# Scores of both key blocks in one run, the output product two rounds late, and the normalising by bank, in a four-layer attention and expert kernel

## The chip, the core and the metric

The kernel runs on one core of a Trainium2 chip. The metric is device time in microseconds (us) of one execution. The core's engines are TensorE (PE; its weight loads are a row of their own, PEld), VectorE (DVE), ScalarE (ACT), GpSimd (POOL) and SyncE (SP, which issues DMAs). Each runs its own list of instructions in order and waits on semaphores for the others. TensorE writes to PSUM only, which has 8 banks of 512 fp32 values in each of 128 partitions; VectorE and ScalarE read it.

## The reference

There are 64 items of 128 tokens with 128 features, and a context of 77 rows for each. Four layers follow each other, each added to the tokens:

```python
x = x + _L0_xattn_ref(ctx_1024, _layernorm(x, axis=-1), mask_BxS2_bk0, ...)   # 8 heads of 64
x = x + _L0_ffn_ref(_layernorm(x, axis=-1), ...)                              # int8 product, 128 -> 128
x = x + _L1_xattn_ref(_layernorm(x, axis=-1), ctx_1024, ...)                  # softmax over the queries
x = x + _L1_ffn_ref(_layernorm(x, axis=-1), ...)                              # one of 8 experts a token
```

The change lies in the first layer. There the queries come from the normalised tokens, and the keys and values from 205 rows: the item's 77 context rows and its 128 tokens.

```python
q = latents @ Wq
kv_input = jnp.concatenate([x, latents], axis=1)
k, v = jnp.split(kv_input @ Wkv, 2, axis=-1)
q = l2norm(q) * q_scale
k = l2norm(k) * k_scale
sim = jnp.einsum('bhid,bhjd->bhij', q, k) * SCALE
sim = jnp.where(full_mask, sim, max_neg)
attn = jax.nn.softmax(sim.astype(jnp.float32), axis=-1).astype(sim.dtype)
out = jnp.einsum('bhij,bhjd->bhid', attn, v)
out = out.transpose(0, 2, 1, 3).reshape(b, m, INNER)
return layer_norm(out @ Wo, ln_o_w, ln_o_b)
```

## The kernel before

Tokens and context stay in SBUF. The context rows are packed at a stride of 80 into blocks of 128, five blocks for eight items; an item's keys and values are one block of its own tokens and one of context, which is shared between neighbours. A round in which a new context block is made is a fresh one (five of eight). Where an item's context lies in two blocks, its context scores are made in two pieces of 64 keys (four items of eight).

The kernel is a software pipeline of rounds, j = -3 to 74, and every engine has its own list, written out round by round in `run`. Rounds 0 to 63 work on the first layer. In one round the items overlap: the query and key products are those of item j + 1, the values, flips and scores those of item j, the weighted values and the output those of item j - 1. (A flip is a transposition on TensorE.) The later layers take items in groups of four: `slot_a`, `slot_b`, `slot_c` and `quantised` hold the TensorE work of one group, a part in each round by rho = (j - 2) mod 4. From j = 64 on the expert tiles run. The pattern of rounds repeats every eight rounds, a lap; rounds are called by j below (round 42 is a rho 0 round, 43 rho 1, 44 rho 2, 45 rho 3).

TensorE's list in a round is this:

1. flips of the scaled queries and keys (L1642; banks 0 to 2, two or three blocks of four), for which it waits for `scaled`, VectorE's scaling by the inverse norm (L1373)
2. `slot_a` into bank 3, then the values of the tokens, and of the context block where it is fresh (three 512-column products each, L1449 to L1451, banks 6 and 5)
3. query and key products of item j + 1 (banks 0 to 2), the rest of the group's work, in rho 0 the ranks of the routing (L1551), which wait for VectorE's one-hot (L1089)
4. weighted values: four heads into bank 4, four into bank 3 (L1671), each row with its sum in a 65th column
5. scores of the token keys, two units into banks 6 and 5 (L1717)
6. flips of the normalised tokens of item j + 2 (L1743, bank 7), flips of the normalised output of item j - 1 (L1749, bank 3), for which it waits for VectorE (`on_done`)
7. scores of the context keys into banks 4 and 6 (L1717, or L1722 in 64-column pieces), behind the first exponential, as bank 6 is used again
8. Wo, the output product (L1765, bank 7), behind ScalarE's copy of the flipped output (L697)

VectorE begins its round with the statistics of the output of Wo (L1288, waits for `wo_done`) and centres it (L1308, `o_cent`). Then come the group's work, the sums of squares of item j + 1 (L1266, L1272), `later` (a further piece of the group's work, in rho 1 the rounding of the quantisation, L1191), the normalising of item j - 1 (reciprocal L1354, product L1356, both banks at once) and, once ScalarE (L654, L657) and GpSimd (L862 to L869) have made the inverse roots, the scaling L1373. ScalarE copies the flips, values and outputs out of PSUM, squares the products (L617) and takes the exponentials (L676), in the order unit 0, token scaling (L688), output copy, units 1, 3, 2.

The lines on the banks, and on the second scores:

```python
ps_v, ps_ot = (ps[:, 6, :], ps[:, 5, :]), ps[:, 3, :]
ps_s = (ps[:, 6, :], ps[:, 5, :], ps[:, 4, :], ps[:, 6, :])
ps_o = ps[:, 7, 2 * P:3 * P]
```

## Time and profile before

| | us |
|---|---|
| median of 3 runs (961.90 to 963.49) | 962.31 |
| profiled execution | 963.14 |
| its span, first to last instruction | 961.40 |
| PE busy in the span | 913.9 (95%) |
| PEld busy | 802.3 (83%) |
| DVE busy | 744.5 (77%) |
| ACT busy | 695.0 (72%) |
| POOL busy | 461.5 (48%) |
| one lap, rounds between 425.22 and 519.92 | 94.70 |

Busy times are those of instructions that run; waits and register work are not in them. The ends of matmuls are modelled, so a busy PE is not PE at its peak. The granted clock of TensorE is full (1.00) in the lap, and 0.99 over the span. In a row of the trace in order of time, the first number is the start from the span's begin, the second how long the group of instructions took, and the brackets at its end name the idle time before it and what ended that.

### The profile page before, as it was taken

The page shows a single profiled execution, that of the slowest core. Times are in us where ns is not written, and L with a number is a line of the kernel's source. Part 1 is how long each engine was busy: PE and PEld are TensorE (multiplying, and loading weights), DVE is VectorE, ACT ScalarE, POOL GpSimd, SP SyncE. Part 2 cuts the span into 40 slices and gives each one's busy share as a digit, 9 for nine tenths or more (in the row PEclk, how much of TensorE's full clock was granted, in tenths as well). Part 3 has the DMA queues.
Part 4 walks back from the last instruction along what each step waited for, and adds up shares of the span by engine and source line. Part 5 has one row for each costly group of instructions (what it writes and reads, how often), then busy time and mean ns, then how long its engine had stood idle before and what let it go on. Part 6 is the DMA issues. An engine that isn't in the chain of part 4 may idle for free.

```text
span 961.4 us, 30821 instructions
## 1 busy us (share of the span) xinstructions
PE 913.9 (95%) x11286; PEld 802.3 (83%) x11286; DVE 744.5 (77%) x2526; ACT 695.0 (72%) x1671; POOL 461.5 (48%) x1094
## 2 busy tenths in 40 slices
PE   6999999999999999999999999999999988878996
PEld 6788888888888888888888888888888778777996
DVE  5566788888888888888888888888889877656553
ACT  3777777777777787878787777777877756554664
POOL 5422433454545453545454545454545356754544
PEclk9999999999999999999999999999999999998998
DMA  6743000000000000000000000000000132181310
GB/s 183 203 122 62 3 2 2 3 13 3 13 2 14 4 10 5 10 6 10 5 11 8 8 7 8 8 7 8 8 8 8 27 72 69 32 143 52 97 35 20
DMA packets 45194, 31.44 MB, mean 33 GB/s; under 512 B 11556, under 2 KB 40167, under 8 KB 45047
## 3 DMA queue, kind: packets, MB, share of 16 engines
q1 hardware_dynamic: 39398, 19.93, 8.9%
q0 software_dynamic: 4320, 8.50, 2.8%
q8 instruction: 92, 1.51, 0.7%
q10 hardware_dynamic: 1328, 1.06, 0.4%
q14 instruction: 56, 0.45, 0.2%
HBM read 17.75 MB, written 12.17 MB: 31 GB/s over the span
## 4 chain that ended last, share of the span: by engine, by line
PE 67%; DVE 15%; ACT 7%; issue 3%; POOL 2%; another core or an unknown queue 1%; DMA 1%; SPq 1%; DVEq 0%; POOLq 0%; ACTq 0%
PE ps L1717 8%; PE ps L1671 8%; PE ps L1642 7%; PE ps L1765 7%; PE ps L1629 5%; PE ps L1621 5%; PE ps L1449 5%; PE ps L1451 4%; PE ps L1450 4%; DVE sumsq L1266 4%; PE ps L1722 3%; PE ps L1749 2%; ACT probs L604 2%; PE ps L1495 1%
## 5 line engine op out<-in xcount | busy, mean ns | idle before, releaser
L1373 DVE TENSOR_TENSOR qk_hat<-ps,rstd 128x512 f32<-128x512 f32 x168 | 106.3, 684 | 42.4 <-POOL rstd L869 42.4
L1266 DVE TENSOR_REDUCE sumsq<-qk_hat 128x8 f32<-128x512 f32 x168 | 107.4, 677 | 28.4 <-ACT qk_hat L617 27.8
L1671 PE MATMUL ps<-v_x,prob 128*64 128x65 f32 x2048 | 126.5, 225 | 0.9 <-ACT w_all L568 0.4
L862 POOL TENSOR_TENSOR rs_t<-rs_y 128x32 f32<-128x32 f32 x73 | 17.9, 245 | 227.9 <-ACT rs_y L657 227.9
L676 ACT ACTIVATE prob<-ps,neg_shift 128x512 f32<-128x512 f32 x128 | 88.3, 690 | 53.8 <-PE ps L1717 53.8
L1671 PE MATMUL ps<-v_c,prob 128*64 128x65 f32 x2048 | 123.2, 222 | 0.0
L1449 PE MATMUL ps<-w_hi,xc_hi 128*128 128x512 f32 x272 | 113.9, 419 | 0.8 <-POOL xc_lo L834 0.8
L1671 PEld LDWEIGHTS ps<-v_x,prob 128*64 128x64 f32 x2048 | 103.6, 138 | 13.0 <-issue 11.3
L1717 PE MATMUL ps<-qT_all,kT_all 64*128 64x128 f32 x1536 | 111.6, 285 | 2.1 <-ACT prob L676 1.1
L617 ACT ACTIVATE qk_hat<-ps 128x512 f32<-128x512 f32 x168 | 97.3, 599 | 15.2 <-PE ps L1451 5.9
L1451 PE MATMUL ps<-w_hi,xc_lo 128*128 128x512 f32 x272 | 106.8, 393 | 0.0
L1450 PE MATMUL ps<-w_lo,xc_hi 128*128 128x512 f32 x272 | 106.3, 391 | 0.0
L1717 PEld LDWEIGHTS ps<-qT_all,kT_all 64*128 64x128 f32 x1536 | 93.2, 187 | 13.2 <-ACT prob L676 8.0
L1671 PEld LDWEIGHTS ps<-v_c,prob 128*64 128x64 f32 x2048 | 103.6, 138 | 0.0
L781 POOL DMA_INDIRECT out_dram<-prob,x_res x71 | 71.6, 1009 | 59.7 <-DVE prob L942 31.7
L1642 PE MATMUL ps<-ident,qk_hat 128*128 128x128 f32 x672 | 85.4, 275 | 0.5 <-DVE qk_hat L1373 0.5
L676 ACT ACTIVATE prob<-ps,mask_now 128x512 f32<-128x512 f32 x128 | 82.3, 707 | 0.3 <-PE ps L1722 0.2
L791 POOL DMA_INDIRECT sorted_rows<-stage,idx x64 | 70.6, 1102 | 16.4 <-issue 15.1
L1642 PEld LDWEIGHTS ps<-ident,qk_hat 128*128 128x128 f32 x672 | 76.7, 143 | 1.0 <-DVE qk_hat L1373 1.0
L1629 PE MATMUL ps<-w_all,kT_all 128*128 x568 | 76.9, 280 | 0.0
L1765 PE MATMUL ps<-wo_sb,o_t 128*128 128x128 f32 x512 | 74.1, 288 | 0.9 <-ACT o_t L697 0.7
L1765 PEld LDWEIGHTS ps<-wo_sb,o_t 128*128 128x128 f32 x512 | 61.9, 191 | 12.4 <-ACT o_t L697 8.0
(245 smaller groups left out, 2269.6 us busy)
## 6 DMA issues: line engine op xcount, KB each, us to landing
x_res<-sorted_rows SPq DMA_DIRECT2D x71, 65.5 KB
w_all<-in_L_ffn_W_dram SPq DMA_DIRECT2D x16, 256.0 KB, 5.8
sorted_rows<-fill SPq DMA_DIRECT2D x8, 327.5 KB
out_dram<-prob,x_res POOLq DMA_INDIRECT x71
sorted_rows<-stage,idx POOLq DMA_INDIRECT x64
ctx_res<-in_ctx_dram SPq DMA_DIRECT2D x8, 115.5 KB
x_res<-in_x_dram SPq DMA_DIRECT2D x1, 768.0 KB
sorted_rows<-fill SPq DMA_DIRECT2D x1, 524.0 KB, 5.6
```

Of the source, the lines that this page charges most:

```text
L617: nc.scalar.activation(sq[:, n * INNER:(n + 1) * INNER], ps_qk[:, n, :], ACT.Square).then_inc(sq_done, 1 if n == 0 or fresh(pos + 1) else 2)
L676: nc.scalar.activation(prob[:, n // 2, n % 2 * INNER:(n % 2 + 1) * INNER], ps_s[n], ACT.Exp, bias=(mask_now[:, par:par + 1] if n > 1 else ...
L1266: nc.vector.reduce_sum(sumsq[:, n * H:(n + 1) * H], sq[:, n * INNER:(n + 1) * INNER].rearrange("p (h d) -> p h d", d=DH), AX).then_inc(ss_ ...
L1373: nc.vector.tensor_tensor(qk_hat[:, n * INNER:(n + 1) * INNER].rearrange("p (h d) -> p h d", d=DH), ps_qk[:, n, :].rearrange("p (h d) -> p ...
L1449: nc.tensor.matmul(dst, tok_hi, w_hi[:, w:w + INNER], start=True, stop=False)
L1450: nc.tensor.matmul(dst, tok_hi, w_lo[:, w:w + INNER], start=False, stop=False)
L1451: return nc.tensor.matmul(dst, tok_lo, w_hi[:, w:w + INNER], start=False, stop=True)
L1629: last = nc.tensor.matmul(ps_y[k % 2], h_t[(k - 2) % 4][:, c, :], flat(w2_all[:, bass.ds(e, 1), c * P:(c + 1) * P]), start=c == 0, stop=c ...
L1642: last = nc.tensor.transpose(ps_qk[:, n, t * P:(t + 1) * P], qk_hat[:, n * INNER + t * P:n * INNER + (t + 1) * P], ident[:, :])
L1671: last = nc.tensor.matmul(dst[half:half + DH, :], prob[:, kt, col + half:col + half + DH], v, start=kt == 0, stop=kt == 1)
L1717: last = nc.tensor.matmul(ps_s[2 * kt + half][:, cols], keys, q_t[rows, cols], start=True, stop=True)
L1765: last = nc.tensor.matmul(ps_o, o_t[:, t * P:(t + 1) * P], wo_sb[:, t, :], start=t == 0, stop=t == PAIRS - 1)
```

## The change

Both scores now stand one behind the other, into four banks of their own, 6, 5, 4 and 3. Banks 4 and 3 hold the weighted values of item j - 1, so the second scores wait for `on_done`, the end of its normalising. VectorE therefore normalises by bank, the heads of bank 4 first, in two halves, and does it ahead of `later`, not behind it. The inverse of the sums of the second attention (L1184 before) goes ahead of the sums of squares. Where the context scores are in pieces of 64 keys, the token scores are too.

The output flips go behind the scores, into bank 6, after the first exponential. Wo of item j - 2 stands in the next round, between the flips of queries and token keys and those of a fresh context block, and writes bank 5. The token flips of item j + 2 go from behind the scores to behind `slot_a`. The token values come next, then queries and token keys, and only then the values of a fresh context block (bank 5, behind `o_cent`) and its keys. `slot_b` always comes behind the products, save for the routing. ScalarE's list follows: token scaling ahead of the values' copy, the copy of the routing's logits ahead of the key copies, exponentials 0, 1, output copy, 3, 2.

TensorE from round 46's first scores to the work ahead of round 47's value products, before (`qk_hat` are scaled queries and keys, `o_n` the normalised output, `xc_hat` normalised tokens):

```order
L1717 MATMUL ps<-qT_all,kT_all 128x128 x8
L1743 MATMUL ps<-ident,xc_hat 128x128 x2
L1749 MATMUL ps<-ident,o_n 128x128 x4
L1722 MATMUL ps<-qT_all,kT_all 64x128 x16
L1765 MATMUL ps<-wo_sb,o_t 128x128 x4
L1642 MATMUL ps<-ident,qk_hat 128x128 x8
L1495 MATMUL ps<-tb_t,ke_t 77x128 x4
```

and now:

```order
L1791 MATMUL ps<-qT_all,kT_all 64x128 x32
L1815 MATMUL ps<-ident,o_n 128x128 x4
L1670 MATMUL ps<-ident,qk_hat 128x128 x8
L1710 MATMUL ps<-wo_sb,o_t 128x128 x4
L1525 MATMUL ps<-tb_t,ke_t 77x128 x4
L1680 MATMUL ps<-ident,xc_hat 128x128 x2
```

The scores are one block, the token flips have left the stretch, and Wo stands behind eight flips rather than ahead of them.

VectorE from the sums of squares to the scaling in a rho 1 round, before (`sinv` is the inverse of the second attention's sums, `rden` that of the first's, `q_round` the quantised tokens):

```order
L1266 TENSOR_REDUCE sumsq<-qk_hat 128x8 [waits sq_done] x3
L1272 TENSOR_SCALAR var_in<-sumsq 128x24 [waits ss_raw]
L1184 RECIPROCAL sinv<-ssum 77x4 [waits m_pr_done]
L1188 RECIPROCAL q_inv<-q_step 128x4 [waits m_step_done]
L1191 TENSOR_SCALAR q_round<-t_a,q_inv 128x128 [waits m_inv_done]
L1191 TENSOR_SCALAR q_round<-t_a,q_inv 128x128 x3
L1354 RECIPROCAL rden<-ps 128x8 [waits pv_done]
L1356 TENSOR_TENSOR o_n<-ps,rden 128x512 [waits rl_done]
L1373 TENSOR_TENSOR qk_hat<-ps,rstd 128x512 [waits rs_ready]
```

and now, where the pair L1380 and L1382 stands twice, once for each bank:

```order
L1223 RECIPROCAL sinv<-ssum 77x4 [waits m_pr_done]
L1290 TENSOR_REDUCE sumsq<-qk_hat 128x8 [waits sq_done] x3
L1296 TENSOR_SCALAR var_in<-sumsq 128x24 [waits ss_raw]
L1380 RECIPROCAL rden<-ps 128x4 [waits pv_done]
L1382 TENSOR_TENSOR o_n<-ps,rden 128x256 [waits rl_done]
...
L1206 RECIPROCAL q_inv<-q_step 128x4 [waits m_step_done]
L1209 TENSOR_SCALAR q_round<-t_a,q_inv 128x128 [waits m_inv_done]
...
L1402 TENSOR_TENSOR qk_hat<-ps,rstd 128x512 [waits rs_ready]
```

The normalising has moved ahead of the rounding, in two halves, and the inverse of the sums ahead of the sums of squares.

The diff, cut to its core:

```diff
-        ps_v, ps_ot = (ps[:, 6, :], ps[:, 5, :]), ps[:, 3, :]
-        ps_s = (ps[:, 6, :], ps[:, 5, :], ps[:, 4, :], ps[:, 6, :])
+        ps_v = (ps[:, 6, :], ps[:, 5, :])
+        ps_s = (ps[:, 6, :], ps[:, 5, :], ps[:, 4, :], ps[:, 3, :])
...
+        def ps_ot(j, inside):
+            return ps[:, 6 if has(j, inside) else 3, :]
+        def ps_o(j, inside):
+            return ps[:, 5, 0:P] if has(j, inside) else ps[:, 7, 2 * P:3 * P]
...
+                if inside or j >= 0:
+                    scaled_tokens()
                 if has(j, inside):
-                    for kt in (0, 1) if fresh(pos) else (0,):
-                        act.wait_ge(v_done, 2 * j + kt + 1)
-                        to = v_c[:, HOME[FRESH[pos % LAP]] % 4, :, 0:DH] if kt == 1 else v_x[:, par, :, 0:DH]
-                        nc.scalar.activation(to, ps_v[kt].rearrange("p (h d) -> p h d", d=DH),
-                                             ACT.Copy).then_inc(v_copied, 1 if fresh(pos) else 2)
+                    values(0)
...
+                if has(j + 1, inside):
+                    squares((0, 1))
+                if has(j, inside) and fresh(pos):
+                    values(1)
+                if has(j + 1, inside):
+                    if fresh(pos + 1):
+                        squares((2,))
...
+                    exps((1,))
+                if not inside and j in (-3, -1):
                     scaled_tokens()
                 if has(j - 1, inside) and not tail(j, inside):
                     outputs_copied()
                 if has(j, inside):
-                    exps((1, 3, 2))
+                    exps((3, 2))
...
                 if has(j - 1, inside):
-                    dve.wait_ge(pv_done, j)
-                    four = [P, 2, H // 2, DH]
-                    nc.vector.reciprocal(rden[:, :, :], ps_pv[:, :, :, DH]).then_inc(rl_done, 1)
-                    dve.wait_ge(rl_done, j)
-                    nc.vector.tensor_tensor(o_n[:, :].rearrange("p (b h d) -> p b h d", b=2, d=DH), ps_pv[:, :, :, 0:DH],
-                                            rden[:, :, :].unsqueeze(3).to_broadcast(four), ALU.mult).then_inc(on_done, 1)
+                    four = [P, H // 2, DH]
+                    for n, b in enumerate((1, 0)):
+                        dve.wait_ge(pv_done, 2 * j - 1 + n)
+                        nc.vector.reciprocal(rden[:, b, :], ps_pv[:, b, :, DH]).then_inc(rl_done, 1)
+                        dve.wait_ge(rl_done, 2 * j - 1 + n)
+                        last = nc.vector.tensor_tensor(o_n[:, b * (INNER // 2):(b + 1) * (INNER // 2)].rearrange("p (h d) -> p h d", d=DH),
+                                                       ps_pv[:, b, :, 0:DH], rden[:, b, :].unsqueeze(2).to_broadcast(four), ALU.mult)
+                    last.then_inc(on_done, 1)
+                if not tail(j, inside):
+                    later(j, par, rho, g, inside)
...
             def seven_free(j, inside):
-                if has(j - 2, inside):
+                pe.wait_ge(xct_sb, B if not has(j + 2, inside) else j + 3)
+                if not has(j, inside) and has(j - 2, inside):
                     pe.wait_ge(o_cent, j - 1)
-                elif has(j + 1, inside):
-                    pe.wait_ge(xct_sb, j + 2)
...
             def slot_a(j, rho, g, inside):
+                if has(j - 1, inside):
+                    pe.wait_ge(exp_done, 4 * j - 1)
...
-                        for t in range(PAIRS):
-                            last = nc.tensor.transpose(ps_qk[:, n, t * P:(t + 1) * P],
-                                                       qk_hat[:, n * INNER + t * P:n * INNER + (t + 1) * P], ident[:, :])
-                        last.then_inc(qkT_done, 1 if n == 0 or fresh(pos) else 2)
+                    flipped(0)
+                    flipped(1)
+                if has(j - 2, inside):
+                    pe.wait_ge(ot_done, j - 1)
+                    if has(j, inside):
+                        pe.wait_ge(exp_done, 4 * j - 2)
+                    else:
+                        pe.wait_ge(xct_sb, B)
+                        pe.wait_ge(o_cent, j - 2)
+                    for t in range(PAIRS):
+                        last = nc.tensor.matmul(ps_o(j, inside), o_t[:, t * P:(t + 1) * P], wo_sb[:, t, :],
+                                                start=t == 0, stop=t == PAIRS - 1)
+                    last.then_inc(wo_done, 1)
+                if has(j, inside) and fresh(pos):
+                    flipped(2)
                 slot_a(j, rho, g, inside)
                 if tail(j, inside):
                     tile(tile_no(j, 0))
+                if (inside or j >= 0) and has(j + 2, inside):
+                    tokens_flipped()
                 if has(j, inside):
-                    if inside or j > 0:
-                        pe.wait_ge(exp_done, 4 * j)
-                    for kt in (0, 1) if fresh(pos) else (0,):
-                        if not inside and j == 0 and kt == 1:
-                            pe.wait_ge(setup_v, SETUP_V)
-                        last = product(ps_v[kt], xc_hi[:, par, kt, :], xc_lo[:, par, kt, :], 2 * INNER)
-                        last.then_inc(v_done, 1 if fresh(pos) else 2)
-                slot_behind = rho != 0 and (inside or j >= E - AHEAD) and has(j + 1, inside)
-                if not slot_behind:
+                    values(0)
...
+                    queries_or_keys(0)
+                    queries_or_keys(1)
+                if has(j, inside) and fresh(pos):
+                    if has(j - 2, inside):
+                        pe.wait_ge(o_cent, j - 1)
+                    if not inside and j == 0:
+                        pe.wait_ge(setup_v, SETUP_V)
+                    values(1)
+                if has(j + 1, inside) and fresh(pos + 1):
+                    queries_or_keys(2)
...
+                    same = halves(pos)[0] == halves(pos)[1]
                     for t in range(PAIRS):
                         cols = slice(t * P, (t + 1) * P)
                         for half in (0, 1):
                             rows = slice(half * DH, (half + 1) * DH)
-                            if kt == 0 or halves(pos)[0] == halves(pos)[1]:
+                            if same:
                                 keys = k_t[rows, 0 if kt == 0 else kept(halves(pos)[0]), cols]
                                 last = nc.tensor.matmul(ps_s[2 * kt + half][:, cols], keys, q_t[rows, cols],
                                                         start=True, stop=True)
                             else:
                                 for key, n in zip((0, DH), halves(pos)):
-                                    keys = k_t[rows, kept(n), t * P + key:t * P + key + DH]
+                                    keys = k_t[rows, 0 if kt == 0 else kept(n), t * P + key:t * P + key + DH]
                                     last = nc.tensor.matmul(ps_s[2 * kt + half][key:key + DH, cols], keys, q_t[rows, cols],
                                                             start=True, stop=True)
...
+                    if has(j - 2, inside) and not fresh(pos):
+                        pe.wait_ge(o_cent, j - 1)
                     scores(0)
+                if has(j - 1, inside):
+                    pe.wait_ge(on_done, j)
+                elif has(j, inside):
+                    pe.wait_ge(s["w_copied"], 6)
+                if has(j, inside):
+                    scores(1)
+                if has(j - 1, inside):
+                    if has(j, inside):
+                        pe.wait_ge(exp_done, 4 * j + 1)
+                    for t in range(PAIRS):
+                        last = nc.tensor.transpose(ps_ot(j, inside)[:, t * P:(t + 1) * P], o_n[:, t * P:(t + 1) * P], ident[:, :])
+                    last.then_inc(onT_done, 1)
                 seven_emptied(j, rho, g, inside)
-                if has(j + 2, inside):
-                    pe.wait_ge(hat_ready, j + 3)
-                    if has(j - 2, inside):
-                        pe.wait_ge(o_cent, j - 1)
-                    for n in (0, 1) if fresh(pos + 2) else (0,):
-                        last = nc.tensor.transpose(ps_xc[:, n * P:(n + 1) * P], xc_hat[:, par, n, :], ident[:, :])
-                    last.then_inc(xcT_done, 1)
-                if has(j - 1, inside):
-                    pe.wait_ge(on_done, j)
-                    for t in range(PAIRS):
-                        last = nc.tensor.transpose(ps_ot[:, t * P:(t + 1) * P], o_n[:, t * P:(t + 1) * P], ident[:, :])
-                    last.then_inc(onT_done, 1)
-                if has(j, inside):
-                    pe.wait_ge(exp_done, 4 * j + 1)
-                    if halves(pos)[0] != halves(pos)[1]:
-                        pe.sem_inc(s["fence_t"], 1)
-                    scores(1)
-                if has(j - 1, inside):
-                    pe.wait_ge(ot_done, j)
-                    if not has(j + 2, inside) and has(j - 2, inside):
-                        pe.wait_ge(o_cent, j - 1)
-                    if has(j + 2, inside):
-                        pe.wait_ge(xct_sb, j + 3)
-                    for t in range(PAIRS):
-                        last = nc.tensor.matmul(ps_o, o_t[:, t * P:(t + 1) * P], wo_sb[:, t, :],
-                                                start=t == 0, stop=t == PAIRS - 1)
-                    last.then_inc(wo_done, 1)
```

## Rows read from the trace of the kernel before

**Rows 1.** One lap: us, busy us of PE, PEld, DVE, ACT, POOL, clock, DMA.
```profile
425.22:519.92 94.70, 93.45 (x1245) 80.47 (x1244) 80.72 (x272) 73.25 (x160) 45.91 (x118) 1.00 0.03 8
```

**Rows 2.** TensorE's weight loads, rounds 42 and 43: start, us, operation, count, idle before.
```profile
518.87 0.97 PEld L1717 LDWEIGHTS ps<-qT_all,kT_all 64*128 64x128 f32 x16
519.97 0.20 PEld L1743 LDWEIGHTS ps<-ident,xc_hat 128*128 128x128 f32 x2
...
521.99 0.97 PEld L1765 LDWEIGHTS ps<-wo_sb,o_t 128*128 128x128 f32 x8 [0.22 <-ACT o_t L697]
522.88 1.34 PEld L1642 LDWEIGHTS ps<-ident,qk_hat 128*128 128x128 f32 x12
...
531.60 0.97 PEld L1717 LDWEIGHTS ps<-qT_all,kT_all 64*128 64x128 f32 x16
...
533.28 0.42 PEld L1749 LDWEIGHTS ps<-ident,o_n 128*128 128x128 f32 x4 [0.45 <-DVE o_n L1356]
...
535.79 1.34 PEld L1642 LDWEIGHTS ps<-ident,qk_hat 128*128 128x128 f32 x12
```

**Rows 3.** TensorE's matmuls, the two forms of a score block.
```profile
509.76 1.10 PE L1722 MATMUL ps<-qT_all,kT_all 64*64 64x128 f32 x32
...
518.88 1.16 PE L1717 MATMUL ps<-qT_all,kT_all 64*128 64x128 f32 x16
```

**Rows 4.** TensorE's weight loads, rounds 41 and 42.
```profile
507.73 0.97 PEld L1717 LDWEIGHTS ps<-qT_all,kT_all 64*128 64x128 f32 x16
...
511.74 0.91 PEld L1642 LDWEIGHTS ps<-ident,qk_hat 128*128 128x128 f32 x8
...
516.15 0.10 PEld L1551 LDWEIGHTS ps<-onehot,upper 128*128 128x128 bf16 x1 [0.26 <-DVE onehot L1089]
```

**Rows 5.** TensorE's weight loads, rounds 38 and 39.
```profile
469.23 0.10 PEld L1551 LDWEIGHTS ps<-onehot,upper 128*128 128x128 bf16 x1 [0.83 <-DVE onehot L1089]
...
475.97 0.91 PEld L1642 LDWEIGHTS ps<-ident,qk_hat 128*128 128x128 f32 x8
...
483.57 0.97 PEld L1717 LDWEIGHTS ps<-qT_all,kT_all 64*128 64x128 f32 x16
...
487.87 1.34 PEld L1642 LDWEIGHTS ps<-ident,qk_hat 128*128 128x128 f32 x12
```

**Rows 6.** TensorE's weight loads, the flips of rounds 45 and 46.
```profile
547.54 0.91 PEld L1642 LDWEIGHTS ps<-ident,qk_hat 128*128 128x128 f32 x8
...
558.54 1.34 PEld L1642 LDWEIGHTS ps<-ident,qk_hat 128*128 128x128 f32 x12
```

**Rows 7.** VectorE in round 45: start, us, operation, count, idle before.
```profile
548.06 0.30 DVE L1288 BATCH_NORM_STATS2 o<-ps 128x6 f32<-128x128 f32 x1
...
554.84 0.20 DVE L1354 RECIPROCAL rden<-ps 128x8 f32<-128x8 f32 x1
555.07 0.69 DVE L1356 TENSOR_TENSOR o_n<-ps,rden 128x512 f32<-128x512 f32 x1
556.95 1.89 DVE L1373 TENSOR_TENSOR qk_hat<-ps,rstd 128x512 f32<-128x512 f32 x3 [1.19 <-POOL rstd L869]
```

**Rows 8.** VectorE in rounds 41 and 42.
```profile
508.95 1.29 DVE L1373 TENSOR_TENSOR qk_hat<-ps,rstd 128x512 f32<-128x512 f32 x2 [0.16 <-POOL rstd L869]
...
512.57 0.30 DVE L1288 BATCH_NORM_STATS2 o<-ps 128x6 f32<-128x128 f32 x1
...
515.79 0.19 DVE L1089 TENSOR_TENSOR onehot<-cand,cmax 128x32 bf16<-128x32 f32 x1
```

**Rows 9.** VectorE in rounds 38 and 39.
```profile
473.33 1.29 DVE L1373 TENSOR_TENSOR qk_hat<-ps,rstd 128x512 f32<-128x512 f32 x2 [0.32 <-POOL rstd L869]
...
477.11 0.28 DVE L1288 BATCH_NORM_STATS2 o<-ps 128x6 f32<-128x128 f32 x1
...
483.18 0.18 DVE L1272 TENSOR_SCALAR var_in<-sumsq 128x24 f32<-128x24 f32 x1
```

**Rows 10.** ScalarE's first exponential of a round.
```profile
520.07 0.69 ACT L676 ACTIVATE prob<-ps,neg_shift 128x512 f32<-128x512 f32 x1 [0.73 <-PE ps L1717]
```

103 lines of the change are left out of this document (65 added, 38 removed).

## The prediction

> **What bounds the kernel now.** I read the engines' busy time over one lap first, then TensorE's weight loads in order of time at the end of a round, then VectorE in the same rounds. Over the lap 425.22 to 519.92, eight rounds in 94.70 us, TensorE's matmuls are busy for 93.45, VectorE for 80.72, ScalarE for 73.25, and the granted clock is 1.00 [rows 1]. So the kernel is bound by TensorE, with VectorE not far behind. The reader is to see in the next view that a busy row is not a full one: the weight loads are busy for only 80.47 of the same 94.70, and the stretch from the first scores to the next flips (518.87 to 522.88) shows where the rest goes [rows 2]. Sixteen score matmuls take 1.10 until the next block's load starts, though their own pace is (1.16 - 0.285)/15 = 0.058, which puts the last start at 0.875: each such block ends with 0.225 of draining [rows 2, 3]. Round 43 has a further wait of 0.45 for the normalised output [rows 2], round 38 one of 0.83 for the one-hot of the routing [rows 5].
>
> The Trainium skill ("Trainium Kernel Development and Optimization", Performance Expectations) says that matmul busy time says little on the distance to the roofline, since matmuls are pipelined, and that the share of weight-load time is the better one. By the matmul row only 1.25 a lap could be won; by the loads up to 14. The trace agrees with it: the 0.225 drains lie inside matmul time.
>
> **TensorE alone.** Call T the first score load of a round and F the first load of the next flips. Before, T to F is 4.01 both with second scores in 128-column form (518.87 to 522.88) [rows 2] and in 64-column form (507.73 to 511.74) [rows 4]. In it the two token flips (0.16, of two blocks) and Wo (0.89, 521.99 to 522.88) are only moved [rows 2]. What stays is both halves of the scores and the four output flips. As one run of 32 matmuls, the last starts after 31 x 0.058 = 1.81; with one drain of 0.225 and four flips of 0.109 (1.34 for twelve, 0.14 the last [rows 2]), 0.44, that is 2.47. Saved: 4.01 - 0.16 - 0.89 - 2.47 = 0.49. In the 64-column form, now used for both halves, the pace is (1.10 - 0.275)/31 = 0.0266 [rows 3]: 63 x 0.0266 + 0.225 + 0.44 = 2.34, saved 0.62. Four rounds of eight have each form: 4 x 0.49 + 4 x 0.62 = 4.4 a lap.
>
> The Trainium skill ("TensorE: Matmul & The Clock Gate", LDWEIGHTS) has a load's time go with its columns, so that 32 loads of 64 would take what 16 of 128 take. By that the second form would save 0.49 too, 0.5 a lap less. The two paces above say otherwise, and I go by them.
>
> Waits that go: round 43's T to F is 4.19 (531.60 to 535.79) with one token flip, 3.96 without its wait, so 0.23 [rows 2]; round 39's is 4.30 (483.57 to 487.87), so 0.29 [rows 5]. Both are waits for the output normalised after VectorE's later work of the group; that work now comes behind it. The one-hot wait, 0.80 beyond the load's usual gap, is in the round whose second values (three matmuls of 0.23, 0.69) now stand ahead of it: gone. Together 1.3 a lap. TensorE alone would take 94.7 - 4.4 - 1.3 = 89.0 a lap.
>
> **VectorE, where the change adds a wait.** Its round begins with the statistics of Wo's output (L1288). Before, Wo ended ahead of the flips and nothing waited. Now two blocks of flips (0.87) and Wo (0.89) come first, and a matmul's result stands about 0.2 behind its load: VectorE can't begin before F + 1.96. Queued behind it are all its work of the round, then the sums of squares, the root on ScalarE and GpSimd, the scaled queries, and for those the next flips wait. Round 45 shows the price. From L1288 at 548.06 to the first scaling at 556.95 it is 8.89, with a wait for the root of 1.19 [rows 7]; one scaling is 0.69. So F to F is at least 1.96 + 8.89 + 0.69 + 0.05 = 11.6, where TensorE alone would take 11.00 (547.54 to 558.54 [rows 6]) - 0.49 = 10.5: 1.1 lost. Before, VectorE began at F + 0.52, so this never showed.
>
> Round 42: VectorE is free 2.93 after the first scaled query (508.95 + 0.69 to 512.57) and gives the one-hot 3.41 later, at 515.98 [rows 8]. With flips some 0.15 behind the scaling, that is F + 6.2; TensorE reaches L1551 at F + 5.46 (before 516.15 - 511.74 = 4.41 [rows 4], now with Wo and the token flips, 1.05, ahead): 0.75 lost there, and about 0.15 at the flips, since the sums start late. Round 39: VectorE is free 3.09 after the scaling (473.33 + 0.69 to 477.11), its sums end 6.2 later, 0.1 behind 483.18 [rows 9], at F + 9.1. Then the two halves of the normalising. The whole costs 0.23 + 0.69 = 0.92 [rows 7]; two halves cost between 0.92 and 1.84, and I take 1.3, since a reciprocal of 0.2 is paid twice and most of the 0.69 goes with the elements. Output ready at F + 10.45; TensorE wants the second scores, which write over the banks it is read from, at F + 7.60 + 0.89 + 0.16 + 0.93 = 9.6 [rows 5]: 0.85 lost. Round 43 is like it, but TensorE's round is longer: I take 0.2, and 0.2 for rounds 38 and 41, where the two engines come out level. Sum 1.1 + 0.9 + 0.85 + 0.4 = 3.2 a lap.
>
> Bounds of this unknown: below, no such wait (0), as the view of TensorE shows them nowhere now; above, the whole 0.72 a round that is won (5.7/8), if every round were as round 45. I take 3.2, the three rounds worked out.
>
> Covered at no cost: the first exponential, 0.69 [rows 10], for which the output flips wait, lies beside the second scores (0.93); if ScalarE came late, each 0.1 would cost 6 us in 63 rounds. Wo's copy follows the second exponential and is done just as Wo's turn comes, 0.87 after the flips begin. On ScalarE the logits' copy now stands ahead of the key copies and waits for a product behind Wo; the keys are then copied by about F + 3.3, and the product that writes over them comes at F + 4.5. Token scaling moves from between the exponentials to ahead of the values' copy, in time that ScalarE has (21 of 94.7). The second values have 1.4 of query and key products ahead of them while VectorE centres the old output (bank 5).
>
> **Sum.** A lap gets 5.7 - 3.2 = 2.5 shorter. Rounds 10 to 63 are 6.75 laps: 16.9. The nine rounds before have little group work, so VectorE isn't late: 9 x 0.55 = 5.0. Load phase and expert tail are as before. 22 off the profiled execution's 963.1 (span 961.4, 1.7 around it) is 941; the median shown, 962.3, is 0.8 lower. I forecast 941.
>
> **Rivals.** (A) VectorE is never late: 5.7 a lap, 38 + 5 = 43 off, 919. For it: VectorE has 14 of 94.7 idle in a lap, and early rounds aren't bound by it. Against: round 45's chain. Chance 0.11. (B) Drains don't go: a change of matmul shape costs its drain wherever it stands, and only what the matmul row shows idle is won, 1.25 a lap: 8 + 1, 953. For it: of the four shape changes of a round two stay. Against: inside one shape no drain is seen. Chance 0.13. (C) Slower: the wait of the second scores for the normalised output, in every round. Before, other work of 0.6 stood between; now it is two halves behind the last sum. The wait is (end of sums - T) + 1.3 - 0.93. It decides once it passes 0.72 on average, that is, sums ending 0.35 after T. Round 45's end 0.5 to 0.6 after it by the above; if all were so, 0.95 - 0.72 = 0.23 lost a round, 63 x 0.23 = 14, 976. Against: round 39's sums end 0.3 ahead of T now [rows 5, 9]. Chance 0.13. (D) What is won and what is newly waited for cancel, or the stretch is hidden by VectorE anyway: 959 to 965. Chance 0.07. The change does what it says, as the order shows.
>
> **Numbers.** Forecast 0.56, own range 930 to 950. The range reaches down into A (926) and up through B (958), leaving C, most of D and the far part of A: about 0.2. A measurement tells some 0.2% (2 us) from none: faster 0.81, same 0.05, slower 0.14.
>
> **What would show it.** T to F without waits near 3.5 in place of 4.01, score loads as one block; round 45 near 11.6 with TensorE waiting for the normalised output or the scaled queries; round 38 without a one-hot wait, round 42 with one; laps near 92.2. Wrong, if the laps are as before, if drains stand between the two scores, or if waits for the normalised output stand in all eight rounds.

## The result, and the profile after

The changed kernel takes 947.0 us (median of ten runs, 941.9 to 949.7) beside 963.4 for the kernel before: a ratio of 0.9822, 95% interval 0.9798 to 0.9846, so 1.5 to 2.0% less time. Run again later, with three variants beside it, it came to 0.9859 (0.983 to 0.9888). The forecast was 941.

The profiled execution has a span of 949.5, with a mean granted clock of 0.986; its time, 951.2, lies above all ten. First, where its time went. The windows of the kernel before: start to the first flip of round 10, rounds 10 to 58, rounds 59 to 62, and the rest; the columns are those of [rows 1].

```profile
0.00:133.29 133.29, 122.55 (x1478) 105.40 (x1479) 88.50 (x252) 94.08 (x188) 50.80 (x180) 0.99 0.39 103
133.29:712.30 579.01, 571.80 (x7607) 492.59 (x7606) 491.50 (x1653) 447.52 (x977) 278.24 (x717) 1.00 0.02 7
712.30:760.77 48.47, 47.02 (x641) 40.16 (x640) 41.75 (x151) 36.55 (x80) 21.11 (x53) 1.00 0.03 8
760.77:961.40 200.63, 172.53 (x1567) 164.13 (x1565) 122.73 (x473) 116.83 (x429) 111.38 (x144) 0.96 0.28 65
```

The same four stretches of the changed kernel, and its lap of rounds 38 to 45, which answers to [rows 1]:

```profile
0.00:128.55 128.55, 117.88 (x1551) 103.36 (x1551) 88.65 (x267) 90.63 (x187) 49.53 (x180) 0.99 0.41 107
128.55:693.04 564.49, 555.81 (x7988) 486.30 (x7989) 493.15 (x1752) 442.71 (x977) 272.23 (x718) 1.00 0.03 8
693.04:742.53 49.49, 45.73 (x687) 39.51 (x687) 44.16 (x160) 36.84 (x80) 21.08 (x54) 1.00 0.03 8
742.53:949.50 206.97, 177.20 (x1572) 169.06 (x1572) 122.77 (x478) 116.58 (x430) 110.75 (x144) 0.94 0.27 63
...
451.18:543.49 92.31, 90.95 (x1309) 79.58 (x1310) 80.85 (x289) 72.49 (x161) 45.40 (x118) 1.00 0.03 8
```

The reader is to subtract line by line: 4.7 won before round 10, 14.5 in rounds 10 to 58, then 1.0 lost in rounds 59 to 62 and 6.3 behind them. Of the first and the last, 0.89 is only moved: the Wo that stood just ahead of a round's first flip now stands behind it (743.46 to 744.35 in round 63), so one Wo leaves the first window and enters the last. Without it, 3.9 is won before round 10 and 5.4 lost at the end. The lap went from 94.7 to 92.3, where 92.2 was forecast.

TensorE's weight loads of the changed kernel at the ends of rounds 38, 40, 42 and 43 (start, us, operation, count, idle before), which answer to [rows 2, 4, 5]:

```profile
457.16 0.10 PEld L1581 LDWEIGHTS ps<-onehot,upper 128*128 128x128 bf16 x1 [0.28 <-DVE onehot L1111]
459.88 1.74 PEld L1791 LDWEIGHTS ps<-qT_all,kT_all 64*64 64x64 f32 x64
461.79 0.42 PEld L1815 LDWEIGHTS ps<-ident,o_n 128*128 128x128 f32 x4 [0.17 <-ACT prob L708]
462.18 0.91 PEld L1670 LDWEIGHTS ps<-ident,qk_hat 128*128 128x128 f32 x8
...
483.33 1.86 PEld L1786 LDWEIGHTS ps<-qT_all,kT_all 64*128 64x128 f32 x32
...
485.71 0.91 PEld L1670 LDWEIGHTS ps<-ident,qk_hat 128*128 128x128 f32 x8
...
505.30 1.90 PEld L1786 LDWEIGHTS ps<-qT_all,kT_all 64*128 64x128 f32 x32
...
508.06 0.95 PEld L1670 LDWEIGHTS ps<-ident,qk_hat 128*128 128x128 f32 x8 [0.32 <-issue]
...
517.84 1.74 PEld L1791 LDWEIGHTS ps<-qT_all,kT_all 64*64 64x64 f32 x64
...
520.37 0.95 PEld L1670 LDWEIGHTS ps<-ident,qk_hat 128*128 128x128 f32 x8 [0.20 <-issue]
```

The scores are one block of 32 or 64 loads. From its first load to the next flips it is 2.30 in the 64-column form without a wait (459.88 to 462.18), and 2.38 in the other in round 40 (483.33 to 485.71); round 42 has 0.32 more idle ahead of the flips, round 43 has 0.20. The one-hot wait of round 38, 0.83 in [rows 5], is 0.28.

Round 45, which the forecast singled out: first TensorE's loads, then VectorE's, as in [rows 6, 7].

```profile
531.57 0.91 PEld L1670 LDWEIGHTS ps<-ident,qk_hat 128*128 128x128 f32 x8
...
539.70 0.97 PEld L1786 LDWEIGHTS ps<-qT_all,kT_all 64*128 64x128 f32 x16
541.66 0.97 PEld L1786 LDWEIGHTS ps<-qT_all,kT_all 64*128 64x128 f32 x16 [1.00 <-DVE o_n L1382]
...
543.49 0.95 PEld L1670 LDWEIGHTS ps<-ident,qk_hat 128*128 128x128 f32 x8 [0.32 <-issue]
```

```profile
533.79 0.30 DVE L1312 BATCH_NORM_STATS2 o<-ps 128x6 f32<-128x128 f32 x1 [0.90 <-PE ps L1710]
...
540.43 0.17 DVE L1380 RECIPROCAL rden<-ps 128x4 f32<-128x4 f32 x1
...
541.19 0.42 DVE L1382 TENSOR_TENSOR o_n<-ps,rden 128x256 f32<-128x256 f32 x1
542.68 1.89 DVE L1402 TENSOR_TENSOR qk_hat<-ps,rstd 128x512 f32<-128x512 f32 x3 [0.88 <-POOL rstd L891]
```

VectorE stands idle 0.90 for Wo, begins 2.22 behind the first flip, is busy from there to the normalised output at 541.5, and the second scores wait 1.00 for it. The round takes 11.92.

### The profile page after: what moved, and what is told of

The parts are those of the page before. It is cut to its first block, busy times and chain, and to the rows that moved or that the text cites. A ratio compares the mean times of both kernels' runs of the same rounds, so it can differ in the third digit from the quotient of the medians.

```text
span 949.5 us, 32083 instructions
## 1 busy us (share of the span) xinstructions
PE 896.6 (94%) x11798; PEld 798.2 (84%) x11798; DVE 748.7 (79%) x2654; ACT 686.8 (72%) x1671; POOL 453.6 (48%) x1094
## 3 DMA queue, kind: packets, MB, share of 16 engines
q10 hardware_dynamic: 1328, 1.06, 0.4%
## 4 chain that ended last, share of the span: by engine, by line
PE 71%; DVE 13%; ACT 6%; issue 3%; POOL 2%; another core or an unknown queue 2%; DMA 1%; SPq 1%; DVEq 0%; POOLq 0%; ACTq 0%
PE ps L1737 10%; PE ps L1670 8%; PE ps L1659 6%; PE ps L1651 6%; PE ps L1710 6%; PE ps L1791 5%; PE ps L1478 5%; PE ps L1480 5%; PE ps L1479 5%; PE ps L1786 4%; DVE sumsq L1290 3%; PE ps L1815 3%; PE ps L1531 1%; DVE q_round L1165 1%
## 5 line engine op out<-in xcount | busy, mean ns | idle before, releaser
L708 ACT ACTIVATE prob<-ps,neg_shift 128x512 f32<-128x512 f32 x128 | 81.0, 683 | 63.0 <-PE ps L1791 40.1
L1670 PE MATMUL ps<-ident,qk_hat 128*128 128x128 f32 x672 | 96.1, 279 | 6.9 <-DVE qk_hat L1402 5.1
L900 POOL TENSOR_TENSOR x_b<-x_res,lno_b 128x128 f32<-128x128 f32 x64 | 33.7, 526 | 92.7 <-DVE x_res L1421 92.7
L1786 PE MATMUL ps<-qT_all,kT_all 64*128 64x128 f32 x1024 | 68.8, 281 | 7.7 <-DVE o_n L1382 6.3
L1659 PEld LDWEIGHTS ps<-w_all,kT_all 128*128 128x128 f32 x568 | 73.0, 201 | 0.0
L1710 PE MATMUL ps<-wo_sb,o_t 128*128 128x128 f32 x512 | 69.8, 279 | 1.5 <-issue 1.5
```

The source lines that it names most:

```text
L708: nc.scalar.activation(prob[:, n // 2, n % 2 * INNER:(n % 2 + 1) * INNER], ps_s[n], ACT.Exp, bias=(mask_now[:, par:par + 1] if n > 1 else ...
L1659: last = nc.tensor.matmul(ps_y[k % 2], h_t[(k - 2) % 4][:, c, :], flat(w2_all[:, bass.ds(e, 1), c * P:(c + 1) * P]), start=c == 0, stop=c ...
L1670: last = nc.tensor.transpose(ps_qk[:, n, t * P:(t + 1) * P], qk_hat[:, n * INNER + t * P:n * INNER + (t + 1) * P], ident[:, :])
L1710: last = nc.tensor.matmul(ps_o(j, inside), o_t[:, t * P:(t + 1) * P], wo_sb[:, t, :], start=t == 0, stop=t == PAIRS - 1)
L1786: last = nc.tensor.matmul(ps_s[2 * kt + half][:, cols], keys, q_t[rows, cols], start=True, stop=True)
```

## Experiments

Two theories were open. In the first, VectorE's loop binds some rounds because it begins with a wait for Wo, and the rest is TensorE with fewer changes of shape. In the second, VectorE is merely full, and the order of its work doesn't matter. Beside them stood the question what the stretch behind round 58 costs. Each ratio is against the kernel before, run on the same chip; laps are rounds 38 to 45.

### The statistics of Wo's output behind three others

```diff
-    dve.wait_ge(wo_done, j - 1)
-    nc.vector.bn_stats(o6, ps_o(j))
     ... statistics of the context, the tokens, the last layer's rows
+    dve.wait_ge(wo_done, j - 1)
+    nc.vector.bn_stats(o6, ps_o(j))
     nc.vector.bn_aggr(o_stat, o6)
```

> VectorE's statistics of Wo's output move behind its three other statistics of the round (0.65 us of work that doesn't need Wo). Theory (VectorE's loop begins with a wait for Wo, and that decides the rounds that it bounds): the wait of 0.90 us in round 45 falls to about 0.25, round 45 goes from 11.92 to 11.3 to 11.5 us, rounds 38 and 41 lose up to 0.3 each, the lap of rounds 38 to 45 goes from 92.3 to 91.1 to 91.6, and the whole gets 5 to 8 us shorter than 947. Rival (VectorE is merely full, and its order doesn't matter): the lap stays at 92.3 and the time at 947.

Measured: ratio 0.9777 (0.9751 to 0.9802), lap 91.52, round 45 11.28, round 41 11.12 where it was 11.32. Round 38 is unchanged, against the theory. VectorE and TensorE in round 45:

```profile
527.18 1.01 DVE L1429 COPY v_c<-v_c 64x512 f32<-64x512 f32 x2
...
529.02 0.30 DVE L1326 BATCH_NORM_STATS2 o<-ps 128x6 f32<-128x128 f32 x1
```

```profile
536.31 0.97 PEld L1784 LDWEIGHTS ps<-qT_all,kT_all 64*128 64x128 f32 x16 [0.34 <-DVE o_n L1380]
```

Three other statistics now stand between the copies and those of Wo's output. No idle time is left ahead of these, and the second scores wait 0.34 instead of 1.00. Round 45 is 0.64 shorter, of the 0.65 that was put ahead of the wait: in this round the wait for Wo is the cause.

### Kept values hardly copied

```diff
-    nc.vector.tensor_copy(v_c[rows, p % 4, :, 0:DH], v_c[rows, HOME[block] % 4, :, 0:DH])
+    w = DH if j < 16 else 4
+    nc.vector.tensor_copy(v_c[rows, p % 4, :, 0:w], v_c[rows, HOME[block] % 4, :, 0:w])
```

> From round 16 on only 4 of the 64 columns of each head are copied where a kept value block is repeated (the rest of that copy is left out), which takes some 1.7 us of VectorE's work out of a lap: in rounds 42, 44 and 45, just ahead of the statistics of Wo's output. Theory (those statistics wait for Wo, not for VectorE): they start at the same 2.2 us behind the first flip, the wait before them in round 45 grows from 0.90 to some 1.5, every round keeps its length within 0.1, and the lap stays at 92.1 to 92.4. Rival (VectorE is merely full): round 45 gets 0.7 shorter, round 42 up to 0.5, the lap comes to 91.1 or less and the time to 940.

Measured: ratio 0.9838 (0.9805 to 0.9871), lap 92.35, no round of it more than 0.03 off. VectorE's busy time in the lap fell from 80.85 to 79.56. Round 45:

```profile
531.51 0.66 DVE L1432 COPY v_c<-v_c 64x32 f32<-64x32 f32 x2
533.41 0.30 DVE L1312 BATCH_NORM_STATS2 o<-ps 128x6 f32<-128x128 f32 x1 [1.24 <-PE ps L1711]
```

The work removed came back as idle time, 0.90 to 1.24 (a short copy still costs 0.33, so less went than was expected). 1.3 us less work on VectorE, taken out just ahead of its wait for Wo, is worth nothing, and 0.65 in another order is worth 0.8 a lap: this speaks against the second theory.

### Token flips between the two halves of the scores

```diff
     flips of queries and keys, Wo
-    tokens_flipped()
     ...
     scores(0)
+    tokens_flipped()
     scores(1)
```

> The token flips go back between the two halves of the scores, so that the scores are two blocks again; all else stays. Theory (each change of shape costs a drain of 0.225 us): in the rounds without a wait (38, 40, 44) first score to next flip grows from 2.30 to 2.37 us by the flips' 0.11 to 0.16 and a further 0.2, to about 2.65 to 2.75; such a round gets some 0.2 longer, the rounds that wait for VectorE (39, 41, 42, 43, 45) absorb it, the lap goes to 92.8 to 93.5 and the time to some 951. Rival (drains cost nothing that another place doesn't cost): first score to flip grows by the flips alone, to 2.45, no round gets longer, and the time stays at 947.

With them ScalarE's token scaling went back between the exponentials, as it must. Measured: ratio 0.9946 (0.9926 to 0.9966), lap 94.10. The end of round 38:

```profile
465.17 0.86 PEld L1787 LDWEIGHTS ps<-qT_all,kT_all 64*64 64x64 f32 x32
466.21 0.20 PEld L1678 LDWEIGHTS ps<-ident,xc_hat 128*128 128x128 f32 x2 [0.17 <-issue]
466.58 0.86 PEld L1787 LDWEIGHTS ps<-qT_all,kT_all 64*64 64x64 f32 x32 [0.17 <-issue]
...
468.00 0.91 PEld L1668 LDWEIGHTS ps<-ident,qk_hat 128*128 128x128 f32 x8
```

First score to next flips is 2.83 against 2.30: two flips of 0.11, and 0.17 idle at each of two changes between scores and flips. Between the two halves in one run nothing is idle (64 loads in 1.74, at 459.88 above), though the wait for the normalised output stands there too. So drains are real, but there are two where I had counted one. The lap lost 1.8, more than expected, and 0.82 of that is round 42, where TensorE waits 1.06 for the one-hot. That part isn't a drain: most of it comes with the token scaling, which moved too. VectorE at the end of round 41, and GpSimd beside it:

```profile
502.27 1.29 DVE L1400 TENSOR_TENSOR qk_hat<-ps,rstd 128x512 f32<-128x512 f32 x2 [0.88 <-POOL rstd L889]
...
503.81 0.89 DVE L1408 TENSOR_SCALAR xc_hat<-ctx_res,xc_stat,rstd 128x128 f32<-128x128 f32 x1
...
505.89 0.30 DVE L1310 BATCH_NORM_STATS2 o<-ps 128x6 f32<-128x128 f32 x1
```

```profile
503.89 0.73 POOL L854 TENSOR_TENSOR xc_lo<-xc_t,xc_hi 128x256 fp32r<-128x256 f32 x1
```

With the token scaling late, GpSimd's subtraction falls beside VectorE's scaled context tokens, which take 0.89 where they take 0.34 in the changed kernel. VectorE is free 2.93 after the first scaled query (502.27 + 0.69 to 505.89), where it is 2.31 in the changed kernel.

### Wo ahead of the query and key flips

```diff
+    Wo
     flipped(0); flipped(1)
-    Wo
     flipped(2)
```

> Wo goes ahead of the query and key flips; all else stays. It then waits for ScalarE's copy of the flipped output, which ends 0.4 to 0.9 us behind the moment at which the flips begin now. Theory: TensorE pays that wait in every round, 0.7 on average, and VectorE's rounds, which could begin 0.9 us earlier, give back at most the 1.0 us wait of round 45 and some 0.5 elsewhere: the lap goes from 92.3 to 95 to 97, the time to 960 to 975. Rival (what VectorE loses by Wo's late place is worth more than the copy's wait): the lap comes to 92 or less.

Measured: ratio 1.015 (1.0127 to 1.0172), lap 96.99. The end of round 43:

```profile
543.62 0.97 PEld L1707 LDWEIGHTS ps<-wo_sb,o_t 128*128 128x128 f32 x8 [0.94 <-issue]
```

ScalarE's copy of its input, at the same place:

```profile
542.95 0.60 ACT L717 ACTIVATE o_t<-ps 128x512 f32<-128x512 f32 x1 [0.20 <-PE ps L1815]
```

Wo starts just behind the end of that copy, 0.94 late, and the rounds of this lap show the same 0.94 each. With the scores in one run, Wo's late place covers the copy; its price is VectorE's wait.

### VectorE's later work of the group, ahead and behind

```diff
     normalised output
-    later(j, ...)          # ahead: put in front of the normalised output
     scaled queries, keys, tokens, residual
+    later(j, ...)          # behind: put here
```

> VectorE's later work of the group goes back ahead of the normalised output, where it stood before the change; all else stays. Theory (the second scores then wait for the output by as much as that work takes): round 43 gets 0.7 longer, round 39 0.5, round 45 0.2, the lap goes from 92.3 to 93.3 to 93.9, and the time to 953 to 958. Rival (VectorE does the same work ahead of the scaled queries in either order, so that only a wait changes its name): the lap stays within 0.3 of 92.3, the time at 947.

Measured: ratio 0.9898 (0.9873 to 0.9922), lap 93.33; round 39 0.52 longer, round 43 0.35, round 45 unchanged. The lap and round 39 are as the theory has them, round 43 loses half of what it gave and round 45 nothing; the rival falls. In round 39 the second scores now wait:

```profile
474.67 0.97 PEld L1786 LDWEIGHTS ps<-qT_all,kT_all 64*128 64x128 f32 x16 [0.95 <-DVE o_n L1384]
```

> VectorE's later work of the group, which the change put between the normalised output and the scaled queries, goes behind the scaled queries, keys and tokens; with it the second part of the table's arithmetic in rounds 59 to 63. Theory (where the root is there in time, that work holds the next flips up): the waits of 0.45 in round 39 and 0.2 in round 43 ahead of the flips go, the lap comes from 92.3 to 91.5 to 91.9, rounds 59 and 61 lose 1.0 to 1.5 each, and the time comes to 941 to 944. Rival (the next round starts later by as much, and loses it there): the lap stays at 92.3, the time at 947.

Measured: ratio 1.0012 (0.9991 to 1.0032), lap 94.67. My theory falls; the rival has the direction, but the lap is 2.3 longer than it has it. Round 43 ends no earlier, and round 44 takes 12.32 where it took 11.20, round 40 12.59 for 11.86. VectorE at the end of round 43, and GpSimd beside it:

```profile
530.14 1.89 DVE L1398 TENSOR_TENSOR qk_hat<-ps,rstd 128x512 f32<-128x512 f32 x3 [1.08 <-POOL rstd L891]
...
532.92 2.01 DVE L1209 TENSOR_SCALAR q_round<-t_a,q_inv 128x128 f32<-128x128 f32 x4
```

```profile
533.41 1.23 POOL L828 TENSOR_TENSOR xb<-x_res,bias_b 128x512 f32<-128x512 f32 x1
```

The root takes about 2.3 us on ScalarE and GpSimd whatever VectorE does. Between the normalised output and the scaled queries the later work lies in that gap; behind the queries it leaves 1.08 of idle time where it was, and delays the next round instead. It even gets longer there: its four products take 2.01 in place of 0.94.

### The output normalised in one piece again

```diff
-    for b in (1, 0): wait for that bank's sums; rden[b]; o_n[b]
+    wait for both banks' sums; rden; o_n
```

> The changed kernel with the output normalised in one piece again. Theory (one piece costs 0.92 where two cost 1.10, but it begins only when the last weighted sum is there, and only in rounds 39, 41, 42 and 45 is VectorE later than that): the second scores wait 0.1 to 0.2 in rounds 38, 40 and 44, round 43 gets 0.2 to 0.3 longer, round 45 stays within 0.1, since its flips wait for the root anyway; the lap goes from 92.3 to 92.7 to 93.2, the time to 949 to 953. Rival (VectorE is full, so 0.18 less a round is worth it): lap 91.5 to 92.0, time 943 to 945.

Measured: ratio 0.9938 (0.9912 to 0.9964), lap 93.74. The theory has the direction, but the lap lost 1.4, more than its 0.9 at most. The second scores now wait in every round, 0.20 to 0.31, and 0.74 in round 45. Rounds 38, 40, 43 and 44 get 0.28 to 0.54 longer; rounds 39, 41, 42 and 45 are within 0.02, as their flips waited before. The end of round 43:

```profile
526.78 0.86 PEld L1790 LDWEIGHTS ps<-qT_all,kT_all 64*64 64x64 f32 x32 [0.31 <-DVE o_n L1381]
```

### Behind round 58

> The kernel before, profiled a second time, for its last stretch. From the first flip of round 63 to the end it took 200.6 us in the profile shown; the changed kernel and four variants of it, with laps from 91.5 to 97.0 us, took 205.2 to 207.7. Theory (the change itself makes the expert tail longer): 199 to 202 again. Rival (that stretch scatters by some 5 us from one execution to the next): anything up to 207.

Measured: 200.8, with a time of 962.2. What follows is the other theory of that stretch.

> The changed kernel with 128 flips of the identity, 16 to 36 at a time, put behind five tiles of the expert tail, at the places where TensorE stood idle for 2 to 4 us and where the granted clock was at 1.2 GHz in part of the microseconds behind. They compute nothing that is used. Theory (the tail is long because its matmuls run at the lower clock behind those idle times): the mean granted clock goes from 0.986 to 0.992 or more, the tail from 207.0 to 201 to 204 us, the time from 947 to 942 to 944. Rival (the tail is set by the waits themselves, for output stores and loads): clock up, tail within 2 us of 206, time 946 to 949.

```diff
+    for i in range({6: 20, 9: 16, 19: 26, 29: 30, 34: 36}.get(k, 0)):
+        nc.tensor.transpose(ps_t[k % 2], ident, ident)
```

Measured: ratio 0.985 (0.9821 to 0.9878). The tail, with 0.99 of the clock:

```profile
739.85:943.80 203.95, 182.86 (x1700) 174.31 (x1700) 124.30 (x478) 116.90 (x430) 111.58 (x144) 0.99 0.27 64
```

The clock came up as meant, from 0.94, and the time did not come down. But the added flips are themselves matmul work (182.86 busy against 177.20), so this doesn't show what the clock alone would give. In this profile the tail lies at the upper end of what the theory allowed, but the next run shows that this says little.

> The changed kernel once more, beside the next three on the same chip. Its laps are 92.3 again; the stretch from the first flip of round 63 to the end, 207.0 in its first profile and 201.9 to 207.7 in seven variants, comes out anywhere in 202 to 208, about 1.3 of it for Wo's later place, and the time at 946 to 949.

Measured: ratio 0.9859, laps of 92.33, tail 203.1; its runs lie between 945.3 and 954.4. In the twelve profiles of the changed kernel and its variants that tail is between 201.9 and 209.4, in the two of the kernel before 200.6 and 200.8. The part that repeats is at its start: from the first flip of round 63 to the first flip of an expert tile it is 10.73 in both profiles before, 11.99 in both of the changed one, and 11.06 with Wo ahead. Of the 1.26 between the first two, 0.89 is the Wo that now stands behind the first flip of round 63; in the kernel with Wo ahead it is in front of it again. At the other end, with no query flips between, Wo of round 64 follows the output's flips at once and waits for ScalarE's copy, in the changed kernel as below and with Wo ahead alike; 0.6 is saved at the scores:

```profile
752.74 0.97 PEld L1710 LDWEIGHTS ps<-wo_sb,o_t 128*128 128x128 f32 x8 [0.94 <-issue]
```

The rest scatters from one execution to the next. What sets it was not found. It goes with the granted clock, though not in every profile: the tail of 201.9 has TensorE busy for 172.2 at a mean clock of 0.96, that of 209.4 for 178.0 at 0.94. Over the twelve runs of the changed kernel on its first chip the time falls from 951.2 at a clock of 0.986 to 941.9 at 0.994. Whether the clock sets the length, or longer waits set the clock, isn't shown.

### A version that beats both

> The statistics of Wo's output behind VectorE's three others, once more, beside the changed kernel. Theory: lap 91.5 against 92.3, 6.1 laps, so 4 to 6 us below the changed kernel on the same chip. Rival (the gain in the laps is given back behind them): within 2 us of it.

Measured: ratio 0.9743 (0.9713 to 0.9774), 941.7 us where the changed kernel beside it took 952.9, lap 91.45. That is 11.2 less, nearly twice what the theory allowed; the laps explain 5 of it, and the rest is as open as the scatter of the tail.

The next kernel adds this for the rounds with the table's arithmetic:

```diff
+    if j >= TOTAL_AT: later(j, ...)      # 59 and on: ahead of the normalised output
     normalised output
-    later(j, ...)
+    if j < TOTAL_AT: later(j, ...)
```

> The statistics moved as before and, in rounds 59 to 63 alone, VectorE's later work of the group back ahead of the normalised output, because the table's arithmetic already stands between that output and the scaled queries there. Theory (in those rounds the two together outlast the root, and the flips wait for it): rounds 59 to 62 go from 49.45 to 48.2 to 48.9 us, laps stay at 91.5, the time is 0.5 to 1.5 below the kernel without it. Rival (the second scores then wait instead): 49.3 to 50, no gain.

Rounds 59 to 62 of it, in one window:

```profile
687.79:736.04 48.25, 46.09 (x687) 39.46 (x687) 43.93 (x160) 36.36 (x79) 21.45 (x54) 1.00 0.03 8
```

Measured: ratio 0.9756 (0.9724 to 0.9788), 943.1 us. Rounds 59 to 62 take 48.25, which is what the theory gives, but in the time it can't be told from the kernel without it. The best version is therefore the changed kernel with the statistics moved: 0.9743 and 0.9777 in two measurements. On the chip that ran both, its interval and that of the changed kernel (0.983 to 0.9888) lie apart.

## Why the prediction came out so, step by step

**Drains: the saving right, and a little larger.** First score to next flips was to be 2.47 and 2.34 in the two forms (the 3.5 named as what to look for had Wo and the token flips in it, which now stand behind the first flip). It is 2.38 and 2.30. Against the 4.01 of [rows 2, 4] without Wo and token flips, that saves 0.58 and 0.66, so 5.0 a lap instead of 4.4. The token flips put back between the scores cost about half of it again (0.53 with their own 0.20), so that half is shown to be drains, at 0.17 a change and not 0.225. The other half may be waits on ScalarE as well, like the 0.22 ahead of Wo in [rows 2], which ended with its copy; no run separates them. The Trainium skill ("Trainium Kernel Development and Optimization", Performance Expectations) has matmul busy time say little on the distance to the roofline; this case agrees: that row left 1.25 to be won in [rows 1], and 2.4 was. The Trainium skill's other rule ("TensorE: Matmul & The Clock Gate", LDWEIGHTS), a load's time by its columns, would have both forms save alike. The trace lies between it and my paces: the forms differ by 0.08, where I had 0.13. The loads alone took 1.74 (64 of 64 columns) and 1.86 to 1.90 (32 of 128), as the paces had it.

**VectorE's loop: the mechanism right, its places half right.** The table gives, for each round, its length, and how much first score to flips exceeds 2.30 or 2.38.

| round | before | after | excess | forecast loss |
|---|---|---|---|---|
| 38 | 12.16 | 11.00 | 0 | 0.1 |
| 39 | 11.90 | 11.67 | 0.50 | 0.85 |
| 40 | 12.33 | 11.86 | 0 | 0 |
| 41 | 11.54 | 11.32 | 0.34 | 0.1 |
| 42 | 11.14 | 11.03 | 0.38 | 0.9 |
| 43 | 12.91 | 12.31 | 0.23 | 0.2 |
| 44 | 11.75 | 11.20 | 0 | 0 |
| 45 | 11.00 | 11.92 | 1.41 | 1.1 |

The excess sums to 2.9, with 3.2 forecast. From 5.0 and 1.3 won to a lap 2.4 shorter, about 1.0 more is missing: 0.25 of it is the one-hot of round 38, where 0.55 was won and not 0.80, and the rest is spread over the rounds and was not located. So it is in part luck that the lap came to 92.3 with 92.2 forecast: 0.6 more was won at the scores and 0.3 less lost to VectorE, and that 1.0 took it back. Round 45 came out 0.3 longer than worked out, because Wo's result stands at 2.22 behind the first flip and not at 1.96. Round 42 was to lose 0.75 at the one-hot and lost nothing there (0.28 idle, against 0.26 in [rows 4]). The step that failed is "VectorE is free 2.93 after the first scaled query", taken from before. It is 2.31 now: 496.23 + 0.69 to 499.23. VectorE in the changed kernel, then GpSimd beside it, then the same two before, at the end of round 41 and the start of 42:

```profile
496.23 1.29 DVE L1402 TENSOR_TENSOR qk_hat<-ps,rstd 128x512 f32<-128x512 f32 x2 [0.88 <-POOL rstd L891]
...
498.20 0.97 DVE L1431 COPY v_c<-v_c 64x512 f32<-64x512 f32 x2
499.23 0.30 DVE L1312 BATCH_NORM_STATS2 o<-ps 128x6 f32<-128x128 f32 x1
```

```profile
496.62 0.73 POOL L856 TENSOR_TENSOR xc_lo<-xc_t,xc_hi 128x256 fp32r<-128x256 f32 x1
```

```profile
511.04 1.50 DVE L1402 COPY v_c<-v_c 64x512 f32<-64x512 f32 x2
```

```profile
510.86 0.85 POOL L834 TENSOR_TENSOR xc_lo<-xc_t,xc_hi 128x256 fp32r<-128x256 f32 x1
```

ScalarE scales the tokens earlier now, so GpSimd's subtraction is over before VectorE's copies begin, and they take 0.97 in place of 1.50. I had carried VectorE's durations over as they stood, though the change moves what runs beside them. The kernel with the split scores bears this out: with the token scaling back it has 2.93 again, and the wait for the one-hot. In round 39 the statistics likewise begin 2.47 behind the scaling and not 3.09. The 0.85 that I placed at its second scores is 0.45 at its flips, for the scaled queries; with the later work out of the way it was no shorter (3.02 from first score to flips), so there it is the root that is late.

**Normalising in two halves: 1.10, not 1.3** (540.43 to 541.53). That they start before the last sum was not in my sum at all; undone, it costs 1.4 a lap.

**Rounds 59 to 62: missed.** I counted 6.75 full laps. In these four rounds VectorE also does the table's arithmetic, and in rounds 59 and 62 it fills the root's gap, where the change put the later work too. VectorE in round 59:

```profile
703.83 0.94 DVE L1209 TENSOR_SCALAR q_round<-t_a,q_inv 128x128 f32<-128x128 f32 x4
704.70 0.45 DVE L1022 CAST table_iota_f<-table_iota_i 128x71 f32<-128x71 int32 x1
...
706.00 1.89 DVE L1402 TENSOR_TENSOR qk_hat<-ps,rstd 128x512 f32<-128x512 f32 x3
```

From the first of these rows to the last nothing waits: 2.2 of work, where the root leaves about 1. TensorE's flips wait 1.53 there, 1.19 behind round 62 and 0.69 behind round 61, so 1.25 to be won became 1.0 lost. With the later work back ahead for these rounds alone they came to 48.25 from 49.4, 0.6 of it in round 59 and 0.5 in round 62.

**Expert tail "as before": missed.** Of the 6.3, 0.89 is the moved Wo. At the start 0.94 is lost, where Wo's wait for the copy has no cover, and 0.6 won at the scores. The rest, from nothing to some 7.5 in the twelve profiles, stays open. Holding the clock up with more flips brought no shorter time.

**The sum.** Before round 10, 4.7 for 5.0 (3.9 without the moved Wo); in rounds 10 to 58, 14.5 for 15.3; for rounds 59 to 63 with the tail 1.6 forecast and 7.4 lost in this execution (6.5 without the moved Wo). In the medians 16.4 was won of 22, so the execution shown lost some 4 more than most.

**Rivals.** (A), VectorE never late, falls with round 45. (B), no drains, falls with the lap and with the split scores. (C), a wait for the normalised output in every round, is seen in round 45 alone; when the halves are joined, every round has one. (D) falls with the interval of the ratio. The cover by the second scores held: the output flips stand 0.17 behind the last score, and so do the token flips behind a score block of the split kernel, where no exponential is awaited.

## What to carry to other kernels

Work moved under cover of other work takes its consumer along: look at what the consumer's engine does first, and put whatever doesn't need the result ahead of it; here 0.65 us of reordered statistics was worth 0.8 a lap, and 1.3 us of work removed ahead of the wait nothing. A duration read beside another engine's work holds only while that work stays beside it. Before work is moved out of a path, see whether it filled a gap that another engine's latency leaves open anyway. And a forecast per lap holds for the laps that are alike: list the rounds at the ends, with what else they do, before multiplying.

## What the runs showed of the hardware

The durations of VectorE's four products in round 43 of the kernel with the later work behind, least, median and longest in ns:

```profile
L1209 DVE TENSOR_SCALAR q_round<-t_a,q_inv x4: 274/382/1205, 532.9 to 534.6; 128x128 f32<-128x128 f32 x4
```

One of them lasted as long as GpSimd's addition beside it (1.23 at 533.41), four times the shortest. The Trainium skill ("SBUF — State Buffer", Who interferes with whom) has one pair of ports shared by the two engines; for VectorE's modes that use both of its pairs, whichever engine came first holds the shared pair for its whole instruction. The trace agrees with it here, in the copies of 1.50 and in the scaled tokens of 0.89 above, though no row shows VectorE's mode. Filling TensorE's idle stretches of the tail with flips kept the granted clock at 0.99 instead of 0.94, without a shorter time.
